# Gathering the node tables while destinations are counted, in a graph network on one core

**Trace summary.** One profiled execution on the slowest core, in us unless ns is written; L12 is line 12 of the kernel. 1 busy time (PEld: TensorE's weight loads), 2 busy tenths in 40 slices (PEclk: granted clock), 3 DMA queues, 4 the chain that ended last, 5 costly groups with the idle time before them and its releaser, 6 DMA issues.

```text
span 10559.5 us, 155261 instructions
## 1 busy us (share of the span) xinstructions
PE 8424.6 (80%) x51313; PEld 4401.3 (42%) x51313; DVE 4386.9 (42%) x10069; ACT 2421.5 (23%) x5988; POOL 4907.8 (46%) x3525
## 2 busy tenths in 40 slices
PE   5988888879889997999999999998888555555553
PEld 5444444435545553333333333332333344444443
DVE  3999999985544433000000000000000355555555
ACT  0566778870000000101111110100000011111111
POOL 1999999700000002455445545550000377777774
PEclk6999999989899998999999999999999655555555
DMA  1124334559789998999999999999999533333334
GB/s 26 39 109 174 157 156 181 216 180 320 269 305 366 365 353 296 389 387 391 386 389 391 389 387 390 389 389 410 410 410 410 174 63 62 62 63 63 63 62 41
DMA packets 1499990, 2660.61 MB, mean 252 GB/s; under 512 B 567637, under 2 KB 949749, under 8 KB 1478583
## 3 DMA queue, kind: packets, MB, share of 16 engines
q1 hardware_dynamic: 1380535, 2467.16, 63.8%
q0 software_dynamic: 111680, 114.40, 5.5%
q10 hardware_dynamic: 7536, 76.01, 1.8%
HBM read 2330.11 MB, written 359.04 MB: 255 GB/s over the span
## 4 chain that ended last, share of the span: by engine, by line
SPq 36%; POOL 30%; PE 18%; issue 8%; DVE 6%; DMA 1%; POOLq 0%; ACT 0%; DVEq 0%; ACTq 0%
SPq L629 28%; POOL slots L764 23%; PE ps L1157 15%; SPq L618 8%; POOL work L764 7%; DVE B L1387 2%; PE ps L1031 1%; DVE F L1385 1%; PE ps L1167 1%; DMA slots<-W_d 1%; PE ps L1107 0%; DMA slots<-coef_d 0%; DVE ST L1636 0%; DMA slots<-hv_d,JS 0%; SPq L535 0%
## 5 line engine op out<-in xcount | busy, mean ns | idle before, releaser
L1157 PE MATMUL ps<-slots,F 128*49 128x448 f32 x13720 | 3196.5, 561 | 322.3 <-DMA slots<-W_d 322.0
L818 POOL DMA_INDIRECT coef_d<-work,IS x1568 | 1519.1, 969 | 3527.3 <-DVE work L1627 3075.5
L764 POOL DMA_INDIRECT slots<-hv_d,JS x1664 | 1625.9, 977 | 1710.0 <-DVE JS L1749 1203.9
L1157 PEld LDWEIGHTS ps<-slots,F 128*49 128x49 f32 x13720 | 1008.1, 127 | 2240.1 <-issue 2211.2
L1068 PE MATMUL ps<-F,B 128*128 128x392 bf16 x7374 | 1670.1, 333 | 20.3 <-ACT B L905 17.6
L1387 DVE SCALAR_TENSOR_TENSOR B<-side,slots 128x384 bf16<-128x384 bf16 x2458 | 1484.1, 604 | 0.0
L1157 PE MATMUL ps<-slots 128*49 128x448 bf16 x14406 | 1390.1, 354 | 62.6 <-DVEq L1741 41.5
L1243 PE MATMUL ps<-slots 128*128 128x49 f32 x3328 | 758.0, 415 | 778.1 <-DVE slots L1773 778.1
L1636 DVE COPY ST<-ps 49x448 f32<-49x448 f32 x238 | 149.3, 627 | 2425.9 <-PE ps L1157 2418.7
L764 POOL DMA_INDIRECT slots<-rec_d,slots x160 | 971.9, 6074 | 284.6 <-DVE slots L1329 225.1
L905 ACT ACTIVATE B<-B,slots 128x128 bf16<-128x128 bf16 x2458 | 967.3, 404 | 493.6 <-DVE B L1387 491.2
(11 more groups left out here) (272 smaller groups left out, 6224.3 us busy)
## 6 DMA issues: line engine op xcount, KB each, us to landing
slots<-W_d SPq DMA_DIRECT2D x980, 1568.0 KB, 18.9
slots<-Cb_d SPq DMA_DIRECT2D x686, 784.0 KB, 6.7
W_d<-slots SPq DMA_DIRECT2D x56, 2744.0 KB, 8.6
Cb_d<-slots SPq DMA_DIRECT2D x56, 1372.0 KB, 12.0
coef_d<-TMP ACTq DMA_DIRECT2D x8, 5355.0 KB, 17.0
slots<-coef_d SPq DMA_DIRECT2D x208, 204.0 KB, 2.6
work<-ea_d SPq DMA_DIRECT2D x196, 160.0 KB, 14.9
ea_d<-in_edge_attr ACTq DMA_DIRECT2D x25, 1250.0 KB, 7.4
```

What stands on the lines that cost most here:

```text
L764: return g.indirect_dma_start(out=to, out_offset=None, in_=table, in_offset=bass.IndirectOffsetOnAxis(ap=index, axis=0))
L818: g.indirect_dma_start(out=coef_d[:, :], out_offset=bass.IndirectOffsetOnAxis(ap=IS[q][:, c:c + 1], axis=0), in_=CO[:, q, c, :], in_offset ...
L1157: ins = nc.tensor.matmul(part[h][o:o + D1, 0:HALF].rearrange("p (u n) -> p u n", u=UPH), FP[parity][:, m % 3, t, 0:D1] if bf16 else Fb[par ...
```

**Starting point.**

| what | before |
|---|---|
| time, median of 3 runs | 10560.87 us (10550.29 to 10562.37) |
| profiled execution, its own time | 10561.26 us |
| span of its trace | 10559.5 us |
| busy: PE / DVE / ACT / POOL | 8424.6 / 4386.9 / 2421.5 / 4907.8 us |
| one-hots of the jobs on DVE (L1387 and L1385), x2458 each | 1484.1 and 762.9 us |
| DMA issues of POOL, record fetches, x160 | 971.9 us busy, 6074 ns each |
| DMA issues of POOL, `dtab` gathers, x49 | 714.3 us busy, 14578 ns each |

**Computes.**

```python
x = _layernorm(x + L0(x, edge_index, ...))            # two graph convolutions
x = _layernorm(x + L1(x, edge_index))                 # 5 steps, degree-weighted
x = _layernorm(x + L2(x, edge_weight, src, dst))      # 10 steps, edge-weighted
# L3
ei = emb[atom_z[src]]
ej = emb[atom_z[dst]]
adapt_logit = jnp.sum(ei * (ej @ adaptW.T), axis=-1, keepdims=True)
gate = gate + adapt_logit
msg = gate * h[dst] * (cw * mj)[:, None]
agg = jax.ops.segment_sum(msg, src, num_segments=N)
```

**Patch.** The waits for the node types and for `e2_d`, and the 98 gathers, move from between the record fetches to a place ahead of the first fetch, behind the wait for the stored records (`s_rec`) and ahead of the wait for the row numbers (`s_rows`). The 49 gathers of `stab` come first, then the 49 of `dtab`. The record fetches follow each other with only their own wait between them.

```diff
             g.wait_ge(s_rec, 16)
+            g.wait_ge(s_nodes, 64)
+            for t in range(TILES):
+                gather(stab[:, t, :], emb[:, :], zi[:, t:t + 1]).then_inc(s_gat, 16)
+            g.wait_ge(s_e2d, 16)
+            for t in range(TILES):
+                gather(dtab[:, t, 0:G], e2_d[:, :], zi[:, t:t + 1]).then_inc(s_gat, 16)
             g.wait_ge(s_rows, 1)
-            node_tiles = list(range(TILES))
             for b in range(BATCHES):
                 if b >= 2:
                     g.wait_ge(s_tp, b - 1)
                 for k in range(8):
                     gather(fetched[b % 2].rearrange("p e k -> p (e k)")[:, k * 2 * FINE:(k + 1) * 2 * FINE], rec_d[:, :], rows_i[:, b, k:k + 1]).then_inc(s_fetch[b % 2], 16)
-                if b == 1:
-                    g.wait_ge(s_nodes, 64)
-                    g.wait_ge(s_e2d, 16)
-                if b >= 1:
-                    for t in node_tiles[3 * (b - 1):3 * b]:
-                        gather(stab[:, t, :], emb[:, :], zi[:, t:t + 1]).then_inc(s_gat, 16)
-                        gather(dtab[:, t, 0:G], e2_d[:, :], zi[:, t:t + 1]).then_inc(s_gat, 16)
-            assert 3 * (BATCHES - 1) >= TILES
```

**After the run.** New time over old: 0.9912, so faster.

| what | before | after |
|---|---|---|
| time, median | 10557.78 us (4 runs, 10550.29 to 10562.37) | 10465.19 us (4 runs, 10460.35 to 10469.08) |
| ratio | 1 | 0.9912, 95% interval 0.9896 to 0.9928 |
| span of the trace | 10559.5 us | 10467.3 us |
| first one-hot of the jobs starts | 261.5 us | 263.3 us |
| last one-hot pair of the jobs starts | 2297.8 us | 2204.9 us |

The kernel is faster by 0.9%. The last three rows of times place the gain: the build (from the first to the last one-hot of the jobs) became 94.7 us shorter (2036.3 to 1941.6 us, each the difference of its two ends), it starts 1.8 us later, and what follows takes 0.7 us more.

The account below looks back on a forecast made before the run. DVE was taken to bound the build, stopping only at batch boundaries for late record fetches. Sum: 10560.9 - 100.4 + 2 to 4, about 10463 us; range 10445 to 10495 us.

Parts of the forecast that it names:

- 100.4 us of waits: Build, batch boundaries: DVE's key_rows waits for the record fetch 15 times, 100.4 us in all, expected to go almost wholly.
- eight of some ten places: Build: two openings a batch, each letting about five gathers through, are more than the eight fetches need.
- GpSimd's gathers hang while VectorE streams one-hots: Build: only some five gathers go through, the next hangs until DVE turns to other work; last node gather 70.58 us.
- the 98 gathers end near 215 us: Counting: 98 gathers x 1.25 us = 123 us, from about 73 us, in some 160 us of idle POOL.
- taken only as a bound: Counting: even with POOL stopped through all of DVE's five later bursts (40 us), gathers end only a few us late.
- The 2 to 4 us that had been allowed for such a delay: Ahead of the first fetch: slower small transfers may cost some us, added to the sum as 2 to 4.
- The opposite outcome: Counting: gathers hang as in the build, 98 take 750 us, time about 11050 us; called unlikely, slower 0.04.

**Why the prediction was right, and which of its terms were off.**

The main cause: VectorE's waits for record fetches at batch boundaries, 94.6 us in 13 waits after the first job, are gone; the build shrank by 94.7 us and neither the stretch ahead of it nor the one behind it changed by more than 2 us. With 1.8 us more ahead of the first job and 0.7 us more behind the last, the sum is -92.2 us, by which the spans differ too.

- The time: forecast 10463 us, measured 10465.19 us (0.9912 of before, 0.9896 to 0.9928). That the two lie 2 us apart is partly luck: the forecast took off some 98 us from 10560.9 us, the median of three runs; the median of four is 10557.78 us, and 92.6 us went.
- The prediction took 100.4 us of waits as the gain. The view it was read from begins ahead of the first job, and 5.8 us of it are waits for the first two fetches, which are issued when the row numbers are there, in either order. Of these 4.9 us remain, and the term was too large by as much: 95.5 us of waits went.
- It said that a batch without node gathers needs eight of some ten places that VectorE's two openings give, so that no wait remains. This held, and the runs show the limit: with two node gathers left in each batch no wait came after the first job and the kernel took 10450.58 us (10544.77 before on the same chip); with four, 61.1 us of waits and 10511.84 us.
- It said that GpSimd's gathers hang while VectorE streams one-hots. With six short copies, 1.64 us, added to each batch on VectorE alone, and the gathers left between the fetches, the hang of 70.6 us became two of 34 and 33 us, the waits after the first job went, and the kernel took 10485.67 us (10544.77 before on the same chip) although the copies cost 32 us. The cause of the hang is VectorE's stream; what in the copies ends it, their form or the gaps between them, wasn't tested. The Trainium skill, "SBUF — State Buffer", section "Who interferes with whom", says that VectorE and GpSimd share a port pair that one instruction holds to its end while the other engine blocks. The runs agree that the one blocks the other, here VectorE GpSimd; but the hang lasts longer than any one instruction, through some 90 pairs of one-hots (70.6 us, 0.76 us a pair); and that it is this port that they contend for, no run here shows.
- It had the 98 gathers end near 215 us. They ended at 231.4 us: they began at 78.1 us instead of 73, and of VectorE's five full bursts of one-hots in the counting four held GpSimd for 7.7 us and one for 3.4 us, close to what the prediction had taken only as a bound. The first fetch was still not held up by their length (GpSimd waited 5.99 us more), but the reading back of the counted starts, from which the row numbers are made, took longer beside them: VectorE waited 12.0 us for it instead of 10.0. In the runs with 62, 26 and no gathers in the counting, where none was left by then, that wait was 9.9 or 10.0 us, and the first job started at 260.3, 261.0 and 260.3 us against 263.3. The 2 to 4 us that had been allowed for such a delay fit the 1.8 us by which the first job came later than before; with one profile of each kernel, that the gathers slow this reading is likely and not shown.
- The opposite outcome, gathers that hang in the counting as in the build, didn't come, because VectorE rests there for 10.10 us after each burst and GpSimd issues eight gathers at 1.25 us in each rest; in the build VectorE streams from one opening to the next.

That the place decides is shown by putting all 98 behind the last fetch: the waits for fetches went just as well, but 80 gathers were left after the last job, VectorE waited 102.3 us for them, and the kernel took 10539.51 us (ratio 0.9995, 0.9986 to 1.0005). What the change uses is the counting, some 150 us in which GpSimd had nothing to do and VectorE rested for more than half of the time.

**What to carry to other kernels.**

Count what an engine that issues gathers can get through in one round beside the engine that blocks it, and compare that with what the round asks for: here, up to ten gathers a batch, more work was free, and beyond it the critical engine paid for the surplus and for the landing. Move the work that isn't wanted yet to a stage in which the blocking engine waits for somebody else, not merely out of the way. The gain here was the sum of the critical engine's own waits inside the stage (94.6 us); the busy time of the engine that hangs (1,755.7 us of gathers in the build before, 1,517.1 us of fetches alone after) and its share of the chain (30% before, 15% after) didn't tell it.

**What the runs showed of the hardware that wasn't expected.**

- In the build an opening in which VectorE didn't wait let the same number of gathers through whatever its contents: after `weight_parts` (1.70 us), after `key_rows` (1.9 us) and after six plain copies (1.64 us) the hanging gather ended and, wherever GpSimd itself had nothing to wait for, four more were issued in 0.94 to 1.22 us each, nearly all of them while VectorE was already streaming again; the next one hung. Why it is four, no run shows.
- What hangs is the place in the order and not the gather: in the run with two left in each batch it was the `stab` gather that hung, 20.6 us a time in 17 of 18 batches (352.0 us busy in all), and the `dtab` gather behind it took 0.945 us; in the kernel before nine of the 17 long hangs fell on a `dtab` gather (these gathers took 14.6 us on average) and the other eight on a record fetch. The costly row of the page named the victim.
- Shorter one-hots hold GpSimd too, but not always from their start: in the counting, four bursts of 57 operations of 112x256 elements held a gather for 7.70 to 7.76 us of their 7.94 us, and the fifth let four through first. With 62 gathers in the counting instead of 98, all four bursts that met gathers let three or four through, held the next for 2.63 to 3.73 us, and took 8.52 to 8.66 us themselves. What decides between the two, no run shows.
